# Edge messages weighted straight from PSUM, segment sums over two banks instead of three

## The chip, the cores and the metric

The kernel runs on one core of a Trainium2 chip. The metric is the device time of one execution in microseconds (us). The kernel before takes 1842.98 us, the median of 3 runs (1841.03 to 1844.25).

## The reference

One block of a graph transformer, on 6250 nodes of 256 features and 100000 edges sorted by target. The node features are normalised, then three parts are added: the input, a graph attention layer over the edges, and a "mix" branch (a linear attention with hyperbolic scalings). A feed-forward layer over half of the nodes follows. The change touches the attention layer alone, which is:

```python
hh = (x @ W).reshape(n, H, D)                      # H = 8 heads, D = 32
scores = leaky_relu(s_src[src] + s_dst[dst], 0.2)  # one per edge and head
m = segment_max(scores, dst)
e = exp(scores - m[dst])
denom = segment_sum(e, dst)
alpha = e / denom[dst]
msgs = hh[src] * alpha[:, :, None]
out = segment_sum(msgs, dst)
```

Everything is computed in fp32.

## The kernel before, in words

**Steps.** The edges are cut into 800 windows of 127 edges, and 16 windows (`NC`) make a step; there are 50 steps. A turn of the hardware loop, called a round below, holds four steps (q = 0 to 3); 12 full rounds and one of two steps do the edges. Row p of a window's tile is one edge, gathered from the node table by GpSimd (800 indirect DMAs) into `rows`, a ring of four steps in SBUF. A row holds, for each head, the score part, a 1 (whose sum is the denominator) and 32 features.

**What a step does.** TensorE picks the target's score parts (L2031, `dst_scores`) and VectorE adds them up as `edge`. TensorE turns them so that a row is one window and head (L2041, `turn_scores`, into `scT`), ScalarE copies the turned scores to SBUF (L1940), and VectorE scans them for a running maximum (L1836, L1839) and subtracts it (L1844). ScalarE takes the exponential (L1947, `weigh`), TensorE turns the weights back (L2047, `turn_weights`, into `wT`), and ScalarE copies them to SBUF (L1954, `copy_weights`, into `weight`). `wT` and `scT` are two halves of one PSUM bank, 5.

**Groups.** The 16 windows of a step are then taken in four groups of four (k = 0 to 3). For each group VectorE builds four one-hot matrices (L1853, `one_hot_sum`, into `S`, two sets in turn) and multiplies the gathered rows with the weights in place (L1864, `messages`). TensorE multiplies one-hot and rows (L2060, `sums`), one sum of 128x264 per window into a bank of PSUM, and ScalarE copies each sum back into the ring (L1961, `evict`). Sum n uses bank 3, 6 or 7 in turn (`z_of`), and waits by the semaphore `sum_out` until the sum that used its bank before has been copied out. After group 3 the step's sums are stored to HBM.

**The mix branch beside it.** The same loop carries the mix branch for blocks of 512 nodes. Its pieces lie in the slots between groups: each engine runs through four slots per step (`pe_slot`, `act_slot`, `dve_slot`), and calls the edge work of group k (`hook`) inside slot k. The order on each engine is the order of this code; there is no planner. Lines of it that matter here:
- step 0: ScalarE squares (L1419) which VectorE adds up (L1567), and the roots L1444 and L1447, which VectorE's scale computation L1594 waits for, as do TensorE's sums of group 2. TensorE's products are L1271, and L1409 takes them out of PSUM.
- step 2: ScalarE's squares L1464 of the attention's output, three in slot 2 behind the weights' copy and the fourth in slot 3 behind group 3 and L1471; VectorE adds them in L1567.
- step 3: the root L1453, then L1433 (square) and L1435 (relu or copy) take TensorE's products L1282 out of PSUM for the next block; L1587 and L1567 on VectorE use them, and L1435 frees the bank for the transposes L1261 of step 0.

The lines that the change touches:

Of the kernel before, what the change touches and what calls it, by code (L numbers as in the profile page):

```python
# [17 lines left out]
ACT = mybir.ActivationFunctionType  # L18

P = 128  # L20
# [4 lines left out]
H = 8  # L25
HD = D // H
ROW = HD + 2
TAB = H * ROW
SUM = H * (HD + 1)
# [4 lines left out]
NC = 16  # L34
# [1607 lines left out]
def edges_and_mix(nc, ctx, sem, L):  # L1642


    A, pb, ident, ones, sc = L["A"], L["pb"], L["ident"], L["ones"], L["sc"]
# [7 lines left out]
    small = L["Area"](L["rS"])  # L1653
# [5 lines left out]
    score, pre, top, w, edge = (small.take(P) for _ in range(5))  # L1659
# [2 lines left out]
    ends = small.take(2 * NC)  # L1662
    ends_pre, ends_top, ends_w = (small.take(2 * NC) for _ in range(3))
    end_w8 = small.take(H)
    weight = small.take(P)
    assert small.at <= 8600
    end_rows, end_sums = rows[0:2 * NC, 2, 0, :], rows[0:2 * NC, 3, 0, :]
    X, Y = pb[4], pb[5]
    Z = (pb[3][:, 0:SUM], pb[6][:, 0:SUM], pb[7][:, 0:SUM])
    z_of = [(q + c) % 3 for q in range(4) for c in range(NC)]  # L1670
    parts = X[:, 0:3 * NC * H].rearrange("p (t k h) -> p t k h", k=3, h=H)
    wT, scT = Y[:, 0:P], Y[:, P:2 * P]


    row_in = [Count(sem(f"row_in{q}"), NC, 16) for q in range(4)]
# [2 lines left out]
    st_built, parts_ready = Count(sem("st_built"), 4), Count(sem("parts_ready"), 4)  # L1678
    edge_ready, scT_ready, score_out = (Count(sem(n), 4) for n in ("edge_ready", "scT_ready", "score_out"))
    top_ready, shifted, hist_out, weighed = (Count(sem(n), 4) for n in ("top_ready", "shifted", "hist_out", "weighed"))  # L1680
    wT_ready, w_copied = Count(sem("wT_ready"), 4), Count(sem("w_copied"), 4)
    carry_in = [Count(sem(f"carry_in{k}"), 4, 16) for k in range(4)]
    S_built, msg_ready = Count(sem("S_built"), 16), Count(sem("msg_ready"), 16)
    summed, sum_out = Count(sem("summed"), 4 * NC), Count(sem("sum_out"), 4 * NC)
# [22 lines left out]
    with nc.Block() as block:  # L1707
# [100 lines left out]
        def _(v):  # L1808
            ch = Chain(v, dve2)
            vec = nc.vector  # L1810
# [46 lines left out]
            def messages(i, q, k):  # L1857

                if k == 0:
                    w_copied.wait(v, i, q + 1)  # L1860
                if not (isinstance(i, int) and i == 0 and q == 0):
                    carry_in[k].wait(v, i, q)
                m = values(rows[:, q % 4, 4 * k:4 * k + 4, :])
                vec.tensor_tensor(m, m, weight[:, 4 * k * H:4 * (k + 1) * H].unsqueeze(2).to_broadcast([P, 4 * H, HD + 1]),  # L1864
                                  ALU.mult).then_inc(msg_ready.sem, 1)

            O.vector(v, ch, st, parts)
# [61 lines left out]
            m = end_rows.rearrange("p (h r) -> p h r", r=ROW)[:, :, 1:ROW]  # L1929
# [4 lines left out]
        def _(s):  # L1934
            act = nc.scalar.activation

            def copy_scores(i, q):

                scT_ready.wait(s, i, q + 1)
                act(score[:, 1:P], scT[:, 1:P], ACT.Copy).then_inc(score_out.sem, 1)  # L1940

            def weigh(i, q):

# [1 line left out]
                first = isinstance(i, int) and i == 0 and q == 0  # L1945
                act(hist[:, bass.ds(4 * i + q, 1)], top[:, 1:2] if first else top[:, 0:1], ACT.Copy).then_inc(hist_out.sem, 1)
                act(w, w, ACT.Exp).then_inc(weighed.sem, 1)  # L1947

            def copy_weights(i, q):

                wT_ready.wait(s, i, q + 1)
                if not (isinstance(i, int) and i == 0 and q == 0):
                    msg_ready.wait(s, i, 4 * q)
                act(weight, wT, ACT.Copy).then_inc(w_copied.sem, 1)  # L1954

            def evict(i, q, k):

                for e in range(4):
                    c = 4 * k + e
                    summed.wait(s, i, q * NC + c + 1)  # L1960
                    act(rows[:, q, c, :].rearrange("p (h r) -> p h r", r=ROW)[:, :, 1:ROW],  # L1961
                        Z[z_of[q * NC + c]].rearrange("p (h r) -> p h r", h=H), ACT.Copy).then_inc(sum_out.sem, 1)

# [3 lines left out]
                MIX.act_b(s, 0, p)  # L1967
            copy_scores(0, 0)
            weigh(0, 0)
            copy_weights(0, 0)  # L1970

            def store_sums(i, q):

# [4 lines left out]
            def body(i):  # L1978
                for q in steps(i):
                    def hook(k):  # L1980
                        if k == 1 and before_end(i, q, 1):
                            copy_scores(i, q + 1)
                        evict(i, q, k)
                        if k == 2 and before_end(i, q, 1):
                            weigh(i, q + 1)
                            copy_weights(i, q + 1)
                        if k == 3:
                            store_sums(i, q)
                    MIX.act_slot(s, i, q, hook)
            all_turns(s, body)  # L1990
            def weigh_ends(k):
# [9 lines left out]
            act(end_sums.rearrange("p (h r) -> p h r", r=ROW)[:, :, 1:ROW],  # L2001
                Z[0][0:2 * NC, :].rearrange("p (h r) -> p h r", h=H), ACT.Copy).then_inc(end_chain, 1)
            s.wait_ge(MIX.fx_stored.sem, 16 * NB)
# [3 lines left out]
        def _(pe):  # L2007
# [28 lines left out]
            def turn_scores(i, q):  # L2036

                edge_ready.wait(pe, i, q + 1)
                if not (isinstance(i, int) and i == 0 and q == 0):
                    w_copied.wait(pe, i, q)  # L2040
                nc.tensor.transpose(scT, edge, ident[:, :]).then_inc(scT_ready.sem, 1)  # L2041

            def turn_weights(i, q):

                weighed.wait(pe, i, q + 1)
                score_out.wait(pe, i, q + 1)
                nc.tensor.transpose(wT, w, ident[:, :]).then_inc(wT_ready.sem, 1)  # L2047

            def sums(i, q, k):

# [41 lines left out]
            for q in (2, 3):  # L2092
# [3 lines left out]
            pe.wait_ge(end_chain, MESSAGES)  # L2096
            mm(Z[0][0:2 * NC, :], L["end_same"][0:2 * NC, :],
               end_rows.rearrange("p (h r) -> p h r", r=ROW)[:, :, 1:ROW], start=True, stop=True).then_inc(end_chain, 1)
# [521 lines left out]
```

## Time and profile before

| | us |
|---|---|
| median of 3 runs | 1842.98 |
| the profiled execution | 1841.24 |
| its span from first to last instruction | 1839.5 |
| VectorE busy in the span | 1511.4 (82%) |
| TensorE busy | 1496.0 (81%) |
| GpSimd busy | 1070.5 (58%) |
| ScalarE busy | 993.7 (54%) |

The loop over the edges lies between about 241 and 1420 us. Before it lies the projection of the nodes, behind it the sum over windows and the feed-forward layer, which the change doesn't touch. In the profile PE is TensorE's matmuls, PEld its weight loads, DVE is VectorE, ACT is ScalarE, POOL is GpSimd. A matmul in fp32 shows as two records, so four sums are "x8".

### The profile page before, as it was taken

Reading aid. Unit: us, or ns where it says so; the run is one execution under the profiler, and the core shown is the slowest. Engines: PE = TensorE matmul, PEld = TensorE weight load, DVE = VectorE, ACT = ScalarE, POOL = GpSimd, SP = SyncE. Lnnn points to the kernel's source line nnn. Section 1 sums busy time; section 2 is a strip of 40 time slices with the busy share of each in tenths; the row PEclk is TensorE's granted clock in tenths of the full one; section 3 lists DMA queues with packets and bytes.
Section 4 is the critical chain, followed back from the end, with each engine's and each line's share of the span. In section 5 each row is a group of like instructions: output and inputs, shape, how many; then the busy total and the mean of one; then the engine's idle time right before and its main releaser. Section 6 shows DMA issues by size and latency. Waiting matters only on the chain. (4 is left out here: it accounts for less than half of the span.)

```text
span 1839.5 us, 24778 instructions
## 1 busy us (share of the span) xinstructions
PE 1496.0 (81%) x5862; PEld 987.5 (54%) x5863; DVE 1511.4 (82%) x2804; ACT 993.7 (54%) x2197; POOL 1070.5 (58%) x960
## 2 busy tenths in 40 slices
PE   4577877888888888888888888888883499999998
PEld 3466345555545554555555555555552265656576
DVE  7356479898989898989898989898985898998977
ACT  2461644656565656565656565656464345455542
POOL 1325737777777777777777777777711764131300
PEclk9898879999999999999999999999987699999999
DMA  9753436676767676767676767676734331011104
GB/s 288 226 151 93 83 120 208 218 254 222 254 211 254 219 251 204 256 213 255 203 252 217 253 202 250 217 253 212 245 126 169 108 107 58 24 46 46 35 1 143
DMA packets 134381, 328.56 MB, mean 179 GB/s; under 512 B 27934, under 2 KB 89022, under 8 KB 127918
## 3 DMA queue, kind: packets, MB, share of 16 engines
q0 software_dynamic: 42384, 121.60, 22.7%
q10 hardware_dynamic: 21038, 125.88, 18.4%
q1 hardware_dynamic: 70896, 80.34, 13.8%
q8 instruction: 26, 0.43, 0.1%
q14 instruction: 37, 0.30, 0.1%
HBM read 193.80 MB, written 133.12 MB: 178 GB/s over the span
## 5 line engine op out<-in xcount | busy, mean ns | idle before, releaser
L1779 POOL DMA_INDIRECT ring<-table_d,src_sb x800 | 875.3, 1094 | 329.3 <-issue 236.9
L2060 PE MATMUL bank<-ring,rS 128*128 128x264 f32 x1600 | 446.0, 422 | 87.5 <-DVE ring L1864 44.1
L2060 PEld LDWEIGHTS bank<-ring,rS 128*128 128x128 f32 x1600 | 309.5, 203 | 235.0 <-issue 153.8
L1961 ACT ACTIVATE ring<-bank 128x264 f32<-128x264 f32 x800 | 302.1, 392 | 182.5 <-PE bank L2060 158.0
L1864 DVE TENSOR_TENSOR ring<-ring,rS 128x1056 f32<-128x1056 f32 x200 | 250.8, 1254 | 1.6 <-ACT rS L1954 1.5
L2535 PE MATMUL bank<-ring,sde 128*128 128x256 f32 x800 | 181.1, 384 | 9.0 <-ACT sde L2474 9.0
L1617 DVE RECIPROCAL r<-r 128x256 f32<-128x256 f32 x104 | 181.9, 1749 | 2.3
L2521 PE MATMUL bank<-sde,ring 128*128 128x512 f32 (+1 forms) x416 | 177.4, 584 | 6.1 <-ACT sde L2474 3.9
L1567 DVE TENSOR_TENSOR r<-r 128x512 f32<-128x512 f32 x169 | 117.0, 692 | 69.5 <-ACT r L1464 32.0
L2535 PEld LDWEIGHTS bank<-ring,sde 128*128 128x128 f32 x800 | 152.5, 193 | 37.1 <-ACT sde L2474 11.3
L1271 PE MATMUL bank<-r,rS 128*128 128x512 f32 x312 | 157.4, 629 | 1.5 <-DVE ring L674 0.7
L1853 DVE TENSOR_TENSOR rS<-iota_f,rank 128x512 f32<-128x512 f32 x200 | 137.8, 689 | 18.3 <-DVE rS L1895 9.0
L2521 PEld LDWEIGHTS bank<-sde,ring 128*128 128x128 f32 x416 | 79.7, 193 | 96.8 <-issue 92.5
L2031 PE MATMUL bank<-sd_nodes,rS 128*128 x800 | 113.3, 181 | 12.9 <-DVE rS L1817 3.9
L1409 ACT ACTIVATE r<-bank,rS 128x512 f32<-128x512 f32 x78 | 60.9, 780 | 98.9 <-PE bank L1271 79.7
L1330 PE MATMUL bank<-rS,r 128*128 128x256 f32 x416 | 105.8, 399 | 6.1 <-DVE r L1621 6.0
L2031 PEld LDWEIGHTS bank<-sd_nodes,rS 128*128 128x128 bf16 x800 | 72.1, 96 | 70.2 <-issue 8.3
L2219 POOL TENSOR_TENSOR ring<-ring,rS 128x1024 f32<-128x1024 f32 x9 | 22.9, 2550 | 136.1 <-ACT ring L2479 136.0
L1271 PEld LDWEIGHTS bank<-r,rS 128*128 128x128 f32 x312 | 60.6, 202 | 61.1 <-issue 57.2
L1330 PEld LDWEIGHTS bank<-rS,r 128*128 128x128 f32 x416 | 80.7, 201 | 19.8 <-DVE r L1621 7.1
L1282 PE MATMUL bank<-r,rS 128*128 128x512 f32 x156 | 78.9, 616 | 14.6 <-ACT r L1435 14.6
L884 PE MATMUL bank<-ring,sde 128*128 128x272 f32 x208 | 58.7, 443 | 30.6 <-ACT ring L767 30.6
(414 smaller groups left out, 2282.4 us busy)
## 6 DMA issues: line engine op xcount, KB each, us to landing
sums_d<-ring ACTq DMA_DIRECT2D x50, 2176.0 KB, 8.3
rS<-rel_dst_d SPq DMA_DIRECT2D x50, 512.0 KB, 3.9
ring<-table_d,src_sb POOLq DMA_INDIRECT x800
table_d<-sde ACTq DMA_DIRECT2D x13, 544.0 KB, 6.5
sde<-xT SPq DMA_DIRECT2D x13, 512.0 KB, 6.8
r<-x SPq DMA_DIRECT2D x13, 512.0 KB, 10.8
fx_d<-r ACTq DMA_DIRECT2D x13, 512.0 KB, 7.4
rS<-x SPq DMA_DIRECT2D x12, 512.0 KB, 3.6
```

The source lines that it names most:

```text
L1271: ins = self.nc.tensor.matmul(self.bank(n), self.wq[:, k, n * P:(n + 1) * P], self.hT[:, k, :], start=k == 0, stop=k == 1)
L1330: ins = self.nc.tensor.matmul(self.pb[1 + j // 2][:, (j % 2) * D:(j % 2 + 1) * D], self.ob[:, m, j * P:(j + 1) * P], self.wres[:, m, :], s ...
L1567: self.nc.vector.tensor_tensor(self.sq_sum, self.sq_sum, self.sq[:, m % 2, :], ALU.add).then_inc(added.sem, 1)
L1617: ch.do(self.nc.vector.reciprocal(half, half))
L1779: g_.indirect_dma_start(out=rows[:, q, c, :], out_offset=None, in_=L["table_d"], in_offset=bass.IndirectOffsetOnAxis(ap=src_sb[:, t:t + 1] ...
L1853: vec.tensor_tensor(S[:, u, :, :], iota_f[:, :].unsqueeze(1).to_broadcast([P, 4, P]), rank[:, bass.ds(i * 4 * NC + 4 * k, 4)].unsqueeze(2) ...
L1864: vec.tensor_tensor(m, m, weight[:, 4 * k * H:4 * (k + 1) * H].unsqueeze(2).to_broadcast([P, 4 * H, HD + 1]), ALU.mult).then_inc(msg_ready ...
L1961: act(rows[:, q, c, :].rearrange("p (h r) -> p h r", r=ROW)[:, :, 1:ROW], Z[z_of[q * NC + c]].rearrange("p (h r) -> p h r", h=H), ACT.Copy ...
L2031: ins = mm(X[:, e * 3 * H:(e + 1) * 3 * H], st[:, e, :], L["sd_nodes"][:, bass.ds(nts[e], 1), :], start=True, stop=True)
L2060: mm(Z[z_of[n]], S[:, k % 2, e, :], rows[:, q, c, :].rearrange("p (h r) -> p h r", r=ROW)[:, :, 1:ROW], start=True, stop=True)\
L2521: ins = mm(h_bank[m % 4][:, 0:w], w1[:, k, m * P:(m + 1) * P], xT[:, k, 0:w], start=k == 0, stop=k == 1)
L2535: ins = mm(pb[4 + j % 2][:, 0:D], h1[:, m, j * P:(j + 1) * P], w2[:, m, :], start=m == 0, stop=m == HC - 1)
```

## The change

Three edits. `messages` reads its weights from `wT` in PSUM and waits for the transpose itself (`wT_ready`); ScalarE's copy, its semaphore and the SBUF buffer are gone. Since the weights of a step are now read during the whole step, `wT` and `scT` exist twice, in bank 5 for even steps and bank 6 for odd ones, and the turn of a step's scores waits until the messages of two steps earlier have read theirs. Bank 6 no longer serves the sums, which go to banks 3 and 7 in turn.

```diff
-    weight = small.take(P)
-    X, Y = pb[4], pb[5]
-    Z = (pb[3][:, 0:SUM], pb[6][:, 0:SUM], pb[7][:, 0:SUM])
-    z_of = [(q + c) % 3 for q in range(4) for c in range(NC)]
+    X = pb[4]
+    Z = (pb[3][:, 0:SUM], pb[7][:, 0:SUM])
+    z_of = [c % 2 for q in range(4) for c in range(NC)]
-    wT, scT = Y[:, 0:P], Y[:, P:2 * P]
+    wT, scT = (pb[5][:, 0:P], pb[6][:, 0:P]), (pb[5][:, P:2 * P], pb[6][:, P:2 * P])
-    wT_ready, w_copied = Count(sem("wT_ready"), 4), Count(sem("w_copied"), 4)
+    wT_ready = Count(sem("wT_ready"), 4)
             def messages(i, q, k):
                 if k == 0:
-                    w_copied.wait(v, i, q + 1)
+                    wT_ready.wait(v, i, q + 1)
...
-                vec.tensor_tensor(m, m, weight[:, 4 * k * H:4 * (k + 1) * H].unsqueeze(2).to_broadcast([P, 4 * H, HD + 1]),
+                vec.tensor_tensor(m, m, wT[q % 2][:, 4 * k * H:4 * (k + 1) * H].unsqueeze(2).to_broadcast([P, 4 * H, HD + 1]),
                                   ALU.mult).then_inc(msg_ready.sem, 1)
             def copy_scores(i, q):
                 scT_ready.wait(s, i, q + 1)
-                act(score[:, 1:P], scT[:, 1:P], ACT.Copy).then_inc(score_out.sem, 1)
+                act(score[:, 1:P], scT[q % 2][:, 1:P], ACT.Copy).then_inc(score_out.sem, 1)
-            def copy_weights(i, q):
-                wT_ready.wait(s, i, q + 1)
-                if not (isinstance(i, int) and i == 0 and q == 0):
-                    msg_ready.wait(s, i, 4 * q)
-                act(weight, wT, ACT.Copy).then_inc(w_copied.sem, 1)
...
                         if k == 2 and before_end(i, q, 1):
                             weigh(i, q + 1)
-                            copy_weights(i, q + 1)
             def turn_scores(i, q):
                 edge_ready.wait(pe, i, q + 1)
-                if not (isinstance(i, int) and i == 0 and q == 0):
-                    w_copied.wait(pe, i, q)
-                nc.tensor.transpose(scT, edge, ident[:, :]).then_inc(scT_ready.sem, 1)
+                if q > 1:
+                    msg_ready.wait(pe, i, 4 * (q - 1))
+                else:
+                    msg_ready.wait_before(pe, i, 4 * (4 + q - 1))
+                nc.tensor.transpose(scT[q % 2], edge, ident[:, :]).then_inc(scT_ready.sem, 1)
             def turn_weights(i, q):
...
-                nc.tensor.transpose(wT, w, ident[:, :]).then_inc(wT_ready.sem, 1)
+                nc.tensor.transpose(wT[q % 2], w, ident[:, :]).then_inc(wT_ready.sem, 1)
```

The order of the engines' work stays, but for the copy that goes. On TensorE, in step 0 before its group 3, the turned weights (first row), two mix products and the four sums of the group read in the kernel before:

```order
L2047 MATMUL bank5<-ident,rS 128x128 [waits score_out,weighed]
L1320 MATMUL bank0<-r1,ones 128x512 [waits o1,diag]
L1271 MATMUL bank1<-r1,rS 128x512 [waits mm_out]
L1271 MATMUL bank1<-r1,rS 128x512
L2060 MATMUL bank3<-ring,rS 128x264 [waits sum_out,msg_ready,S_built]
L2060 MATMUL bank6<-ring,rS 128x264 [waits sum_out]
L2060 MATMUL bank7<-ring,rS 128x264 [waits sum_out]
L2060 MATMUL bank3<-ring,rS 128x264 [waits sum_out]
```

The same place of the changed kernel, where the sums are L2052 and the turn is L2039:

```order
L2039 MATMUL bank6<-ident,rS 128x128 [waits score_out,weighed]
L1320 MATMUL bank0<-r1,ones 128x512 [waits o1,diag]
L1271 MATMUL bank1<-r1,rS 128x512 [waits mm_out]
L1271 MATMUL bank1<-r1,rS 128x512
L2052 MATMUL bank3<-ring,rS 128x264 [waits sum_out,msg_ready,S_built]
L2052 MATMUL bank7<-ring,rS 128x264 [waits sum_out]
L2052 MATMUL bank3<-ring,rS 128x264 [waits sum_out]
L2052 MATMUL bank7<-ring,rS 128x264 [waits sum_out]
```

The first bank now comes back at the third sum of the group instead of the fourth. On ScalarE, around the end of group 2 in step 0, the rows before are the exponential's three, the copy of the weights, the square, the next product and the first two evictions of group 3:

```order
L1946 ACTIVATE rS<-rS 128x1 [waits shifted]
L1947 ACT_TABLE_LOAD
L1947 ACTIVATE rS<-rS 128x128
L1954 ACTIVATE rS<-bank5 128x128 [waits msg_ready,wT_ready]
L1419 ACTIVATE r1<-r1 128x512 [waits mm_out]
L1409 ACTIVATE r1<-bank1,rS 128x512 [waits mm_ready]
L1961 ACTIVATE ring<-bank3 128x8x33 [waits summed]
L1961 ACTIVATE ring<-bank6 128x8x33 [waits summed]
```

In the changed kernel they are:

```order
L1945 ACTIVATE rS<-rS 128x1 [waits shifted]
L1946 ACT_TABLE_LOAD
L1946 ACTIVATE rS<-rS 128x128
L1419 ACTIVATE r1<-r1 128x512 [waits mm_out]
L1409 ACTIVATE r1<-bank1,rS 128x512 [waits mm_ready]
L1953 ACTIVATE ring<-bank3 128x8x33 [waits summed]
L1953 ACTIVATE ring<-bank7 128x8x33 [waits summed]
```

The copy and both of its waits are gone; the square follows the exponential at once.

## Rows read from the trace of the kernel before

**Rows 1.** Busy time by window, us: (x) instructions, TensorE clock, DMA share, GB/s.

```profile
core 0: us, PE busy (x) PEld busy (x) DVE busy (x) ACT busy (x) POOL busy (x), PEclk, DMA share, GB/s
241.00:1420.00 1179.00, 965.17 (x3858) 627.80 (x3858) 1013.73 (x1653) 704.49 (x1697) 831.02 (x760) 0.94 0.66 221
...
670.00:674.00 4.00, 3.64 (x14) 3.15 (x13) 3.96 (x7) 0.67 (x2) 3.23 (x3) 0.50 0.80 276
```

**Rows 2.** VectorE's waits, 250 to 1400 us: total us, times, longest.

```profile
DVE r L1567 <- ACT r L1464: 29.4, 24, 1.4
DVE r L1587 <- ACT r L1435: 22.8, 12, 2.2
...
DVE r L1567 <- ACT r L1419: 4.6, 3, 1.6
```

**Rows 3.** VectorE's timeline, one round: start, duration, [idle before <- what ended it].

```profile
614.37 0.69 DVE L1587 TENSOR_TENSOR r<-r 128x512 f32<-128x512 f32 x1 [1.78 <-ACT r L1435]
...
619.85 0.69 DVE L1567 TENSOR_TENSOR r<-r 128x512 f32<-128x512 f32 x1 [0.30 <-ACT r L1433]
...
631.17 0.17 DVE L1594 TENSOR_SCALAR rS<-rS 128x8 f32<-128x8 f32 x1 [1.48 <-ACT rS L1447]
...
642.55 0.69 DVE L1567 TENSOR_TENSOR r<-r 128x512 f32<-128x512 f32 x1 [0.23 <-DVE r L1617]
...
684.14 1.42 DVE L1567 TENSOR_TENSOR r<-r 128x512 f32<-128x512 f32 x2 [1.38 <-ACT r L1464]
...
688.45 0.73 DVE L1567 TENSOR_TENSOR r<-r 128x512 f32<-128x512 f32 x1 [1.12 <-ACT r L1464]
```

**Rows 4.** Groups of VectorE instructions by line and shape: busy us, mean ns | idle before.

```profile
L1864 DVE TENSOR_TENSOR ring<-ring,rS 128x1056 f32<-128x1056 f32 x200 | 250.8, 1254 | 1.6 <-ACT rS L1954 1.5
...
L1567 DVE TENSOR_TENSOR r<-r 128x512 f32<-128x512 f32 x169 | 117.0, 692 | 69.5 <-ACT r L1464 32.0 <-ACT r L1419 25.8 <-ACT r L1433 3.7
...
L1581 DVE TENSOR_TENSOR r<-r,bank 128x512 f32<-128x512 f32 x52 | 35.3, 679 | 3.2 <-DVE rS L1632 1.9 <-PE bank L1292 1.2
...
L1825 DVE TENSOR_TENSOR rS<-ring,bank 128x128 f32<-128x128 f32 x50 | 19.5, 390 | 3.9 <-PE bank L2031 3.5
```

**Rows 5.** Timeline, a group that TensorE paces: first and third matmul record, three evictions.

```profile
652.85 0.48 PE L2060 MATMUL bank<-ring,rS 128*128 128x264 f32 x1 [1.49 <-DVE ring L1864]
...
653.39 0.39 PE L2060 MATMUL bank<-ring,rS 128*128 128x264 f32 x1
...
653.60 0.39 ACT L1961 ACTIVATE ring<-bank 128x264 f32<-128x264 f32 x1 [1.42 <-PE bank L2060]
...
654.04 0.39 ACT L1961 ACTIVATE ring<-bank 128x264 f32<-128x264 f32 x1
...
654.93 0.39 ACT L1961 ACTIVATE ring<-bank 128x264 f32<-128x264 f32 x1
```

**Rows 6.** Timeline, two groups 3 that ScalarE holds (steps 3 and 2).

```profile
615.49 0.39 PE L2060 MATMUL bank<-ring,rS 128*128 128x264 f32 x1
...
617.30 0.49 PE L2060 MATMUL bank<-ring,rS 128*128 128x264 f32 x1 [0.31 <-ACT ring L1961]
...
618.05 0.39 ACT L1961 ACTIVATE ring<-bank 128x264 f32<-128x264 f32 x1 [0.23 <-PE bank L2060]
...
683.00 1.60 PE L2060 MATMUL bank<-ring,rS 128*128 128x264 f32 x6
```

**Rows 7.** ScalarE's timeline, the same round: exponential, square, evictions, copy of the weights.

```profile
612.27 0.31 ACT L1947 ACTIVATE rS<-rS 128x128 f32<-128x128 f32 x1
...
613.25 0.59 ACT L1433 ACTIVATE r<-bank 128x512 f32<-128x512 f32 x1
...
639.34 1.57 ACT L1961 ACTIVATE ring<-bank 128x264 f32<-128x264 f32 x4
...
641.48 0.63 ACT L1419 ACTIVATE r<-r 128x512 f32<-128x512 f32 x1 [0.57 <-ACT ring L1961]
...
682.80 0.28 ACT L1954 ACTIVATE rS<-bank 128x128 f32<-128x128 f32 x1 [2.31 <-issue]
...
684.53 0.94 ACT L1961 ACTIVATE ring<-bank 128x264 f32<-128x264 f32 x3
```

More of the change, by code:

```diff
@@ L1969, in _ @@
             weigh(0, 0)
-            copy_weights(0, 0)
             def store_sums(i, q):
```

## The prediction

> **What bounds the kernel now.** I read the windows of the middle stretch first, then the engine waits, then the timelines of one round. A "round" is four steps of 16 edge windows (one turn of the loop), each step has four "groups" of four segment sums, and groups are called 0 to 3 as in the code. Between 241 and 1420 us VectorE works 1014 of 1179 us, TensorE 965, GpSimd 831, ScalarE 704 [rows 1]. So VectorE is the fullest, but TensorE is nearly as full, and VectorE's idle time is not spread evenly: it is a few waits per round, always for ScalarE [rows 2]. The reader is to see there that they return with nearly the same length once per round (12 waits for L1435) or twice (24 for L1464); L1419 has only 3. One round on VectorE's timeline shows their places [rows 3]: 1.78 us before L1587 (late in step 3), 0.30 before the last square sum (start of step 0), 1.48 before the scales L1594 (step 0), no wait for ScalarE at 642.55, 1.38 and 1.12 around the end of step 2. A round lasts about 92 us (not quite 13 of them lie in the 1179). So the time of the loop is VectorE's own work plus these waits, and a change on TensorE or ScalarE counts exactly as far as it moves the ScalarE instruction that ends one of them. I price one round at those places and multiply by the 12 passages from one round to the next.
>
> **Part 1: messages read PSUM.** 200 multiplications of 1254 ns [rows 4]. The nearest rows with a PSUM operand are L1581 (679 ns, 128x512) against L1567 (692 ns, the same shape, SBUF alone): no dearer. The other end is L1825, 390 ns for 128x128 with one PSUM and one ring operand. The two rows without PSUM give (1254 - 692) / (1056 - 512) = 1.03 ns per element, so 692 - 384 x 1.03 = 295 ns for 128: L1825 is 0.10 us dearer, though its ring operand is read with gaps, which alone may explain it. Bounds: -0.01 to +0.10 us x 200 = -3 to +19 us. I take 0, by the row of the larger shape, which reads contiguous runs as the messages do.
> The Trainium skill (VectorE: DVE Perf Modes, the TRN2 errata) gives 120 fixed cycles for a PSUM source against 58 for SBUF at 0.96 GHz. By that rule, as an estimate, 65 ns x 200 = 13 us would be added. The trace's 679 against 692 ns speaks against it.
>
> **Part 2: ScalarE's copy of the weights goes.** 50 copies, and with them what they wait for. In step 3 the copy makes L1433 start at 613.25; the Exp before it ends at 612.27 + 0.31 = 612.58 [rows 7], so L1433 can come 0.67 us earlier, and VectorE's 1.78 us wait ends with L1433's partner L1435. In step 2 the copy stands at 682.80 after 2.31 us of idleness [rows 7], waiting for messages still using the old copy, and three squares (L1464) queue behind it, for which VectorE then waits 1.38 us. That wait goes. Late next is the fourth L1464, behind the evictions of group 3 (the 1.12 us wait at 688.45). In step 0 what stands behind the copy is a square whose sum VectorE takes later without a wait; I count nothing. The first copy, before the loop, gives back some 0.4 us once (its 0.28 and a handover).
> TensorE's turn of the scores now waits for messages of two steps ago instead of the copy; those are a whole step (over 20 us) old, cost 0. Behind it on TensorE's queue are the row sums and the group 1 sums, and nothing there is held.
>
> **Part 3: two banks.** This is the dear one. The sums run at 0.445 us each (evictions at 654.04 and 654.93, two apart). The eviction starts 0.75 us after a sum whose weight load is exposed (652.85 to 653.60) and 0.65 after one whose load was hidden (653.39 to 654.04); it takes 0.39, and the exposed start costs the next sum 0.10 (0.54 to the next instead of 0.44) [rows 5]. When a sum waits for an eviction, it starts about 0.05 after the eviction's end and its load is exposed, which puts 0.75 between the sum at 617.30 and its eviction at 618.05 [rows 6].
> With three banks the fourth sum needs the first eviction: 0.65 + 0.39 + 0.05 = 1.09 us, while its turn comes at 3 x 0.445 = 1.34: no wait. With two banks the third sum needs it, and its turn comes at 0.89: a wait of 0.20, plus 0.10 for the exposed load. So a group that TensorE paces costs **+0.30 us**, on TensorE and on the eviction of its last sum alike. Where ScalarE is late and starts its first eviction at A, the last sum before started at A + 0.45 and its eviction at A + 1.20; now the third sum starts at A + 0.45, the fourth at A + 1.00, its eviction at A + 1.65 to 1.75: up to **+0.55**. At half clock (0.50 in 670 to 674 [rows 1]) a sum's pitch is 0.88 us and nothing waits.
> Most of the 200 groups have slack behind them, because TensorE waits for messages next. Those without slack are in one chain from step 3 to step 0.
>
> **One round, step by step** (shifts against the times of before, TensorE and ScalarE being in a chain):
> - Step 3, groups 1 and 2: the evictions of group 1 precede ScalarE's root, its L1435 releases TensorE's next products and these precede group 2, and the Exp follows. Exp +0.60. L1433 without the copy: +0.60 - 0.67 = -0.07, so L1587 comes at 614.30.
> - Step 3, group 3: sums start at 615.49 + 0.60 = 616.09, their first eviction could start at 616.74. Before, it started at 617.30 - 0.05 - 0.39 = 616.86, because ScalarE was late; now ScalarE is free 0.07 earlier, at 616.79. The fourth sum starts at 617.78, its eviction at 618.42 instead of 618.05 [rows 6]: +0.37. Behind it stand L1433 and L1435, whose end gives VectorE its square sum at 619.85 and TensorE the bank for its transposes: both +0.37.
> - Step 0, groups 0 and 1, TensorE continuously busy between: +0.30 each. Evictions of group 1 end at +0.97; square, table load and roots follow, so L1594 comes at 631.17 + 0.97.
> - Step 0, group 2: +0.30 again up to the Exp and the products behind it (+1.27). Group 3, ScalarE late: evictions start at 639.34 + 1.27 = 640.61, and the last starts 1.65 later, at 642.26, instead of 639.34 + 1.57 - 0.39 = 640.52: +1.73. The square L1419 of 641.48 then ends at 643.84; VectorE, at 642.55 before, would be ready at 643.52 and waits until 643.87: +1.32 in all [rows 3, 7].
> - Steps 1 and 2: TensorE catches up, since it waits for messages there. Group 2 of step 2 is +0.30, the freed L1464 starts early enough all the same. Group 3 starts at 683.30 instead of 683.00, but its evictions no longer wait until 684.53 for the squares: first at 684.05, last 1.65 later at 685.7, where it was before (684.53 + 1.20) [rows 6, 7]. So the 1.38 us that go before the first square sum come back before L1567 at 688.45: 0.
>
> Sum: +1.32 us x 12 = +15.8 us; the short last round about +0.9 (groups 0 and 1 of its step 0), the opening -0.4: **+16.3 us**. The profiled execution took 1841.24 us (span 1839.5), 1.7 below the median of the runs. 1841.24 + 16.3 = 1857.5 us.
>
> **Rivals.**
> - *The third sum hardly waits, and the copy is worth its place* (faster). It needs a bank to be free earlier than I read, or TensorE to absorb 0.30 per group. Then step 3 gains 0.67 at L1587 and about 0.5 remains at L1594; in step 2 the evictions of group 3 start at 683.75 instead of 684.53, are paced by the sums again and end 0.6 us earlier, before the fourth L1464. 1.1 us x 12 = -13: 1828 us. It decides below a cost of about 0.1 us per group. For it: 0.445 us of pitch against 0.39 of eviction looks balanced. Against: the bank's whole turn is 1.19 us from an exposed start, over 0.89. 15%.
> - *Both cancel.* The chain from step 3 to step 0 has more slack than I see, because ScalarE's other waits there are VectorE's. Gain and loss of 0.5 to 1 us per round: 1840 to 1847 us. 12%.
> - *The clock.* TensorE falls to half clock after idling (rows 1 have such a stretch). In three rounds a stretch of this kind lies in step 0 and costs 4.6 us in three waits for L1419, 1.5 each [rows 2]; in the others it doesn't. More gaps between sums could bring it into all 12: 9 x 1.5 = +14, giving 1871 us; or remove the three: -5, within my range. 8%. The Trainium skill (TensorE: Matmul & The Clock Gate, the section on psum-queue depth-cycling) tells of small idle gaps between groups that cycle through banks making the clock swing. The gaps here would be 0.2 us at a time, against the long ones after which the trace shows the fall, so I give it little.
> - *PSUM reads are dear.* By L1825's 0.10 us, up to +19 us on top, half of it lost in the existing waits: about 1867 to 1876 us. 5%.
>
> **How the numbers follow.** 60% for the forecast, with its own range 1848 to 1867: a cost per group between 0.2 and 0.45, and ±5 for the clock. 0.2% of 1843 us is 3.7 us, about what runs can tell apart; so "same" is 1839.3 to 1846.7. Slower: 60 + 8 + 5 = 73%. Same: 12%. Faster: 15%. The range reaches from 1838 (leaving out the faster rival, 14%) to 1874 (leaving out some 4%).
>
> **What would show it.** In the profile after: the sums' evictions take 2.0 to 2.2 us from first start to last end of a group instead of 1.73; TensorE's idle time before sums, ended by ScalarE, appears about 200 times at 0.2 us. VectorE's wait before L1587 is about 1.4 us, before L1594 about 2.1 us, before the square sum in step 0 a new one of 0.3 us for L1419; the double wait of 1.38 + 1.12 becomes one of about 2.5 us. Messages stay at 1.24 to 1.26 us. A round grows by 1.3 us. I am wrong if TensorE's third sum doesn't wait, if messages exceed 1.3 us, or if L1594 comes no later after the messages of step 3 than before.

## The result

The changed kernel takes 1866.4 us (median of 4 runs, 1864.5 to 1869.8) against 1842.0 us before (4 runs, 1838.1 to 1844.3). The ratio is 1.0137, 95% interval 1.0114 to 1.0160: slower by 24.4 us, between 21 and 29. The forecast was 1857.5 us, slower by 16.3 us against the profiled execution.

On the page of the profile after, the five engines have the same counts of instructions but for the 50 copies of ScalarE. Its span is 1864.6 us, 25.1 longer:

```profile
PE 1532.9 (82%) x5862; PEld 964.5 (52%) x5863; DVE 1510.5 (81%) x2804; ACT 985.8 (53%) x2147; POOL 1028.8 (55%) x960
...
L2052 PE MATMUL bank<-ring,rS 128*128 128x264 f32 x1600 | 473.4, 423 | 92.4 <-DVE ring L1863 39.6
L1953 ACT ACTIVATE ring<-bank 128x264 f32<-128x264 f32 x800 | 307.1, 390 | 295.5 <-PE bank L2052 277.4
...
L1863 DVE TENSOR_TENSOR ring<-ring,bank 128x1056 f32<-128x1056 f32 x200 | 249.4, 1247 | 1.1 <-PE bank L2039 1.1
```

VectorE is as busy as before (1510.5 against 1511.4), so the loss is all waiting. The message takes 1247 ns with its PSUM operand, 7 ns less than in [rows 4]. The 800 evictions are as long as before, but ScalarE now waits 277 us for the sums, against 158. The row of before:

```profile
L1961 ACT ACTIVATE ring<-bank 128x264 f32<-128x264 f32 x800 | 302.1, 392 | 182.5 <-PE bank L2060 158.0
```

The group of waits below answers to [rows 2] (VectorE, 250 to 1420 us: total, times, longest):

```profile
DVE rS L1594 <- ACT rS L1447: 29.1, 13, 3.9
DVE r L1567 <- ACT r L1464: 27.9, 12, 2.4
DVE r L1567 <- ACT r L1433: 20.7, 12, 2.5
DVE r L1587 <- ACT r L1435: 18.4, 12, 1.7
DVE rS L1628 <- ACT rS L1453: 13.8, 12, 1.6
DVE r L1567 <- ACT r L1419: 9.4, 11, 2.4
```

L1464's waits are half as many and twice as long, as forecast. L1435's fell from 22.8 to 18.4. L1433 rose from 3.7 to 20.7 and L1419 from 4.6 to 9.4. L1433 has a longest wait of 2.5 us and a mean of 1.7, so it has two sizes; that is taken up below.

One wait of the list is in neither [rows 2] nor the forecast: VectorE's L1628 in step 3, for ScalarE's root L1453. It is in every round, some 8 us before L1587. In total it rose from 12.5 to 13.8 us, and in a short round from 0.60 to 0.98. So the fall at L1587 is not all a gain: VectorE also comes there later. From L1628 to L1587 it is 7.35 us now (800.19 to 807.54) and was 7.84 (606.53 to 614.37 in [rows 3]), with nearly these lengths in every round. In the two kernels below that have two banks and the copy it is 8.1 to 8.3. So two banks add 0.3 to 0.5 us there, and the copy's absence takes off 0.8 to 0.9. The wait's row in the view of [rows 2], and the instruction before and after:

```profile
DVE rS L1628 <- ACT rS L1453: 12.5, 12, 2.1
```

```profile
606.53 0.16 DVE L1628 TENSOR_TENSOR rS<-rS 128x4 f32<-128x4 f32 x1 [0.60 <-ACT rS L1453]
...
800.19 0.16 DVE L1628 TENSOR_TENSOR rS<-rS 128x4 f32<-128x4 f32 x1 [0.98 <-ACT rS L1453]
```

One short round on VectorE's timeline, the places of [rows 3] in the same order (start, duration, idle before):

```profile
790.50 0.69 DVE L1567 TENSOR_TENSOR r<-r 128x512 f32<-128x512 f32 x1 [2.36 <-ACT r L1464]
...
807.54 0.69 DVE L1587 TENSOR_TENSOR r<-r 128x512 f32<-128x512 f32 x1 [1.48 <-ACT r L1435]
813.52 0.69 DVE L1567 TENSOR_TENSOR r<-r 128x512 f32<-128x512 f32 x1 [0.80 <-ACT r L1433]
825.45 0.30 DVE L1594 TENSOR_SCALAR rS<-rS 128x8 f32<-128x8 f32 x1 [2.16 <-ACT rS L1447]
837.27 0.69 DVE L1567 TENSOR_TENSOR r<-r 128x512 f32<-128x512 f32 x1 [0.54 <-ACT r L1419]
```

For [rows 5], ScalarE's evictions of a group that TensorE paces (start, time of the merged rows, xcount, idle before):

```profile
733.89 0.83 ACT L1953 ACTIVATE ring<-bank 128x264 f32<-128x264 f32 x2 [0.40 <-PE bank L2052]
735.08 0.84 ACT L1953 ACTIVATE ring<-bank 128x264 f32<-128x264 f32 x2 [0.36 <-PE bank L2052]
```

Its sums on TensorE are the first row below. The third row is group 3 of the same step, which ScalarE begins late and which answers to the 639.34 row of [rows 7]:

```profile
733.14 2.35 PE L2052 MATMUL bank<-ring,rS 128*128 128x264 f32 x8 [1.63 <-ACT rS L1447]
735.33 1.31 PE L2021 MATMUL bank<-sd_nodes,rS 128*128 x8
...
740.44 1.05 PE L2052 MATMUL bank<-ring,rS 128*128 128x264 f32 x4
741.75 1.16 PE L2052 MATMUL bank<-ring,rS 128*128 128x264 f32 x4 [0.26 <-ACT ring L1953]
742.75 1.03 PE L2021 MATMUL bank<-sd_nodes,rS 128*128 x8
```

TensorE's rows of before at the same two places, late group first:

```profile
638.46 2.03 PE L2060 MATMUL bank<-ring,rS 128*128 128x264 f32 x8
640.32 1.19 PE L2031 MATMUL bank<-sd_nodes,rS 128*128 x8
...
652.85 2.04 PE L2060 MATMUL bank<-ring,rS 128*128 128x264 f32 x8 [1.49 <-DVE ring L1864]
654.73 1.16 PE L2031 MATMUL bank<-sd_nodes,rS 128*128 x8
```

The evictions now come in pairs: the third starts 1.19 us after the first (733.89 to 735.08), where two evictions lay 0.89 apart in [rows 5] (654.04 to 654.93). TensorE goes on 2.19 us after the group's start (733.14 to 735.33) where it was 1.88 (652.85 to 654.73 before), and 2.31 us in the late group (740.44 to 742.75) where it was 1.86 (638.46 to 640.32 before): +0.31 and +0.45. This is so all over the loop: in 182 of the 200 groups the third eviction starts 1.18 to 1.20 us after the first. The forecast expected some 200 waits of TensorE for ScalarE of 0.2 us each; the list of waits has only 44 (24 before), because the rows of successive matmuls overlap, which hides most of a gap of this size.

**Where the 25.1 us of the span lie.** Three marks can be read from VectorE's timelines: the first and the last L1594 (one per round) and the first instruction of the next stage (L2251 before, L2243 after).

| | before | after | difference |
|---|---|---|---|
| first L1594 | 258.5 | 257.8 | -0.7 |
| first to last L1594 (12 rounds) | 1107.1 | 1127.4 | +20.4 |
| last L1594 to next stage | 48.9 | 49.1 | +0.1 |
| next stage to the end | 425.0 | 430.3 | +5.3 |

So the three stretches up to the end of the edge loop give 19.8 us. The last 5.3 lie in code that the change doesn't touch; in eleven of the kernels below, whose code is the same there, this stretch took 427.8 to 431.0 us. So 430.3 is usual, and it is the profiled execution of before that was short there (425.0). But that execution lies within 1 us of the median of before, so what it saved at the end it had lost earlier: three kernels below that are as fast as before and differ little from it reached the next stage at 1410 to 1414 us, where it took 1414.5. So the change probably costs between 20 and 24 us up to the end of the loop; the one pair of profiles doesn't say more closely.

The 20.4 us are not spread evenly over the 12 rounds. The first two rounds give 2.8 and 3.7 us, the next nine 12.3 together (1.37 each), the last 1.6.

### The profile page after: what moved, and what is told of

It reads as the page before. It is cut to its first block and busy times, and to the rows that moved or that the text cites. A ratio compares the mean times of both kernels' runs of the same rounds, so it can differ in the third digit from the quotient of the medians.

```text
span 1864.6 us, 24698 instructions
## 1 busy us (share of the span) xinstructions
PE 1532.9 (82%) x5862; PEld 964.5 (52%) x5863; DVE 1510.5 (81%) x2804; ACT 985.8 (53%) x2147; POOL 1028.8 (55%) x960
## 5 line engine op out<-in xcount | busy, mean ns | idle before, releaser
L1778 POOL DMA_INDIRECT ring<-table_d,src_sb x800 | 831.4, 1039 | 389.4 <-issue 233.1
L2052 PE MATMUL bank<-ring,rS 128*128 128x264 f32 x1600 | 473.4, 423 | 92.4 <-DVE ring L1863 39.6
L1953 ACT ACTIVATE ring<-bank 128x264 f32<-128x264 f32 x800 | 307.1, 390 | 295.5 <-PE bank L2052 277.4
L2052 PEld LDWEIGHTS bank<-ring,rS 128*128 128x128 f32 x1600 | 281.6, 199 | 294.2 <-issue 138.4
L1863 DVE TENSOR_TENSOR ring<-ring,bank 128x1056 f32<-128x1056 f32 x200 | 249.4, 1247 | 1.1 <-PE bank L2039 1.1
L1567 DVE TENSOR_TENSOR r<-r 128x512 f32<-128x512 f32 x169 | 117.0, 692 | 83.3 <-ACT r L1464 30.7
L2021 PE MATMUL bank<-sd_nodes,rS 128*128 x800 | 119.2, 182 | 13.4 <-DVE rS L1816 3.9
L1409 ACT ACTIVATE r<-bank,rS 128x512 f32<-128x512 f32 x78 | 60.8, 780 | 91.6 <-PE bank L1271 75.6
```

The costliest lines, as they stand in the source:

```text
L1567: self.nc.vector.tensor_tensor(self.sq_sum, self.sq_sum, self.sq[:, m % 2, :], ALU.add).then_inc(added.sem, 1)
L1778: g_.indirect_dma_start(out=rows[:, q, c, :], out_offset=None, in_=L["table_d"], in_offset=bass.IndirectOffsetOnAxis(ap=src_sb[:, t:t + 1] ...
L1863: vec.tensor_tensor(m, m, wT[q % 2][:, 4 * k * H:4 * (k + 1) * H].unsqueeze(2).to_broadcast([P, 4 * H, HD + 1]), ALU.mult).then_inc(msg_re ...
L2021: ins = mm(X[:, e * 3 * H:(e + 1) * 3 * H], st[:, e, :], L["sd_nodes"][:, bass.ds(nts[e], 1), :], start=True, stop=True)
L2052: mm(Z[z_of[n]], S[:, k % 2, e, :], rows[:, q, c, :].rearrange("p (h r) -> p h r", r=ROW)[:, :, 1:ROW], start=True, stop=True)\
```

## The experiments

The theory: two banks cost, because a bank's turn (0.65 to 0.75 us from a sum's start to its eviction's start, 0.39 of eviction, 0.05 back to TensorE) is longer than two sums; the missing copy gives back a part. The rivals: reading PSUM costs, or TensorE's clock.

**Two banks alone.**

```diff
-    Z = (pb[3][:, 0:SUM], pb[6][:, 0:SUM], pb[7][:, 0:SUM])
-    z_of = [(q + c) % 3 for q in range(4) for c in range(NC)]
+    Z = (pb[3][:, 0:SUM], pb[7][:, 0:SUM])
+    z_of = [c % 2 for q in range(4) for c in range(NC)]
```

> The kernel before with one edit: the segment sums rotate over banks 3 and 7, ScalarE's copy of the weights stays and messages read SBUF. Theory (the two banks cost, the copy's absence gives something back): slower than the changed kernel, since each group costs 0.3 us and the 0.67 us after the exponential of step 3 are not given back: about +2.3 to +2.9 us a round, 1870 to 1877 us. TensorE waits for ScalarE's evictions about 200 times more than before. Rival (reading the weights from PSUM is what costs): near 1845 to 1850 us, much below the changed kernel.

1884.5 us, ratio 1.0244 (1.0186 to 1.0303): slower than the changed kernel, as the theory says, but by more than it says. First to last L1594 takes 1144.4 us, +37.4 on before. So the two banks cost 37 us in the loop, and the changed kernel's other edits give 17 of them back. How much of either is the clock comes below.

**PSUM reads with the copy kept.** The changed kernel with `copy_weights` back, with its waits, and its target read by nobody. It has the turned weights in two banks by the step, as the changed kernel has; otherwise it differs from the kernel with two banks alone in where messages read:

```diff
                 if k == 0:
-                    wT_ready.wait(v, i, q + 1)
+                    w_copied.wait(v, i, q + 1)
...
+                act(weight, wT[q % 2], ACT.Copy).then_inc(w_copied.sem, 1)
```

> The changed kernel with ScalarE's copy of the weights put back where it was, with its waits, its result read by nobody: messages still read PSUM, but wait for the copy. It differs from the two-bank kernel with SBUF weights only in where messages read. Theory (reading PSUM costs nothing): the same as that kernel, rounds of 95.6 us, 1880 to 1885 us. Rival (PSUM reads cost 0.1 us each, or give something): 20 us more, or less than 1875.

1884.0 us, ratio 1.0214 (1.0166 to 1.0262), loop 1144.7 us: the same as with two banks alone, 0.3 us apart. Where messages read costs nothing; all the 17 us come from the absence of the copy and of its waits.

**Two buffers for the copy, three banks.**

```diff
-    weight = small.take(P)
+    weight = (small.take(P), small.take(P))
...
-                if not (isinstance(i, int) and i == 0 and q == 0):
-                    msg_ready.wait(s, i, 4 * q)
-                act(weight, wT, ACT.Copy).then_inc(w_copied.sem, 1)
+                if q > 1:
+                    msg_ready.wait(s, i, 4 * (q - 1))
+                else:
+                    msg_ready.wait_before(s, i, 4 * (4 + q - 1))
+                act(weight[q % 2], wT, ACT.Copy).then_inc(w_copied.sem, 1)
```

> The kernel before with one edit: ScalarE copies the weights into two SBUF buffers by the step's parity, so the copy no longer waits for the messages of the step before; three banks stay. Theory: the wait of 2.3 us before the copy in step 2 goes, three squares come 2 us earlier, the evictions of group 3 start 0.7 us earlier, and VectorE's two waits for L1464 shrink from 2.5 to about 1.9 us in sum: -0.6 us x 12 = -7, 1835 us. Rival (the copy's wait hid behind TensorE's chain altogether): 1842 us.

Ratio 1.0003 (0.9969 to 1.0036): no gain. The wait did shrink as expected, from 1.38 + 1.12 to 1.96 us in this round, whose L1594 rows stand 90.8 us apart, against 91.4 in a short round before:

```profile
902.15 0.17 DVE L1594 TENSOR_SCALAR rS<-rS 128x8 f32<-128x8 f32 x1 [1.57 <-ACT rS L1447]
...
958.89 0.69 DVE L1567 TENSOR_TENSOR r<-r 128x512 f32<-128x512 f32 x1 [1.96 <-ACT r L1464]
...
992.92 0.17 DVE L1594 TENSOR_SCALAR rS<-rS 128x8 f32<-128x8 f32 x1 [1.50 <-ACT rS L1447]
```

But that was the only such round. The others took 92.1 to 93.5 us, with a second half-clock stretch in each, in step 0 or step 3; before, four of the ten rounds between the first and the last are without one. The gain of 0.6 us per round was lost to the clock.

**One bank.** `Z = (pb[3][:, 0:SUM],)`, `z_of` all zero.

> The kernel before with all sums in bank 3. Theory (a bank's turn from an exposed start is 0.75 + 0.39 + 0.05 = 1.19 us): evictions of a group come 1.19 us apart instead of 0.445, a group takes 2.2 us more, and TensorE, whose round is 80% full, becomes the bound: +25 to +35 us a round, 2150 to 2260 us. Rival (the turn is shorter than I read): evictions less than 1.1 us apart.

2332 us, above the 2260 expected, rounds of 123 to 138 us. The mean granted clock of this kernel is 0.847, which the expectation hadn't priced; what the clock makes of the 72 us is not shown. What the run was for is exact (ScalarE, one group):

```profile
817.52 0.39 ACT L1961 ACTIVATE ring<-bank 128x264 f32<-128x264 f32 x1
818.71 0.39 ACT L1961 ACTIVATE ring<-bank 128x264 f32<-128x264 f32 x1 [0.80 <-PE bank L2060]
819.90 0.39 ACT L1961 ACTIVATE ring<-bank 128x264 f32<-128x264 f32 x1 [0.80 <-PE bank L2060]
821.10 0.39 ACT L1961 ACTIVATE ring<-bank 128x264 f32<-128x264 f32 x1 [0.80 <-PE bank L2060]
```

A bank's turn is 1.19 us, the sum of the three terms read with three banks.

**Shorter evictions, with two banks and with three.** Only the first four heads' columns are evicted, so the other heads' sums are left out.

```diff
-                    act(rows[:, q, c, :]...[:, :, 1:ROW], Z[...]..., ACT.Copy)
+                    act(rows[:, q, c, :]...[:, 0:H // 2, 1:ROW], Z[...]...[:, 0:H // 2, :], ACT.Copy)
```

> The changed kernel with ScalarE evicting only the first half of each sum's columns, so an eviction takes about 0.28 instead of 0.39 us; the sums of the other heads are left out of the result. Theory (a bank's turn of 0.65 + eviction + 0.05 against 0.89 for two sums): the third sum waits about 0.09 instead of 0.20 us, a group costs 0.2 instead of 0.3, and where ScalarE is late the fourth sum comes 0.1 earlier; plain rounds 92.0 instead of 92.6, 1866 - 7 = 1859 us. Rival (the wait is a fixed handover and not the eviction): 1866 us.

> The kernel before (three banks) with the halved evictions, as the control for the changed kernel with them; the sums of the other heads are left out of the result. Theory: with three banks the sums pace the evictions, so a shorter eviction gives only its own end, 0.11 us earlier at the three or four places that VectorE waits for: 0.4 us a round, 1838 us; so most of the 24 us that halving gave with two banks was the bank's turn. Rival: ScalarE's time as such was what halving freed: 1820 us.

With two banks 1841.9 us, ratio to before 0.9996 (0.9970 to 1.0022), so 24 us less than the changed kernel. With three banks 1.0000 (0.9971 to 1.0029): nothing. An eviction takes 281 ns instead of 390. The pairs come closer (ScalarE, changed kernel with halved evictions):

```profile
608.89 0.28 ACT L1953 ACTIVATE ring<-bank 128x132 f32<-128x132 f32 x1 [0.17 <-PE bank L2052]
609.33 0.28 ACT L1953 ACTIVATE ring<-bank 128x132 f32<-128x132 f32 x1 [0.16 <-PE bank L2052]
609.97 0.28 ACT L1953 ACTIVATE ring<-bank 128x132 f32<-128x132 f32 x1 [0.36 <-PE bank L2052]
```

Third after first 1.08 us, 0.11 less than 1.19.

By the medians, ScalarE's time is worth nothing with three banks and the whole loss with two. The pair is a less clean control than that, because the clock differs: with three banks and short evictions every one of the ten rounds between the first and the last has a half-clock stretch in step 0 or step 3, where before four have none. Rounds that have one such stretch took 91.6 to 92.2 us, against 92.7 to 92.9 before, so shorter evictions give 0.7 to 1.1 us a round there too, and the clock takes it back. With two banks a round without such a stretch fell by 1.6, from 92.6 to 91.0. So the bank's turn is worth roughly the difference, 0.5 to 0.9 us a round, which is near the 0.6 expected; the rest of the 24 us is ScalarE's earlier ends and the clock. That is why the size was missed threefold (7 us expected, 24 measured).

**Idle work on TensorE, one place.** Transposes of the identity ahead of the wait for the scores of step 3, in the changed kernel and in the kernel before:

```diff
+                if q in (3,):
+                    for _ in range(14):
+                        nc.tensor.transpose(scT[q % 2], ident[:, :], ident[:, :])
                 edge_ready.wait(pe, i, q + 1)
```

> The changed kernel with 14 idle transposes of the identity on TensorE in step 2, ahead of its wait for the scores, where it is idle for 2.7 us just before the half-clock stretch of each round. Theory of the clock: the stretch follows the idling, so it goes; the group 1 sums then take 2.2 instead of 3.9 us, the chain to the fourth L1464 is 1.6 us shorter, and the rounds with a second stretch (94.9 instead of 92.6 us) become rarer: 1866 - 20 to - 30, about 1840 us. Rival: the stretch has another cause or only moves, 1862 to 1870 us.

> The kernel before with 16 idle transposes at the same place, where it is idle for 3.5 us. Theory of the clock: as above, 1.5 us a round from the chain and up to 1.4 us in every second round: 1842 - 20 to - 27, about 1819 us. Rival: no effect, 1842 us.

1.0145 (1.0066 to 1.0224) and 0.9998 (0.9964 to 1.0031) of before: no effect in either. TensorE of the kernel before with the idle work:

```profile
665.04 1.91 PE L2042 MATMUL bank<-ident 128*128 128x128 f32 x16
668.68 0.33 PE L2044 MATMUL bank<-ident,rS 128*128 128x128 f32 x1 [1.73 <-DVE rS L1830]
...
671.02 3.22 PE L2063 MATMUL bank<-ring,rS 128*128 128x264 f32 x8 [1.19 <-DVE ring L1864]
674.03 2.44 PE L1330 MATMUL bank<-rS,r 128*128 128x256 f32 x8
676.83 2.04 PE L2063 MATMUL bank<-ring,rS 128*128 128x264 f32 x8 [0.36 <-DVE ring L1864]
```

The half clock came later and was shorter, so it does depend on what TensorE did before: in windows of 2 us the granted clock is below full speed from 670 to 676 us here, and from 668 to 678 in the kernel before. But it wasn't prevented. And it costs nothing there: the group 2 sums wait for VectorE's messages (0.36) even so.

**Idle work in six places.** In the changed kernel, and in the kernel with three banks and two copies. The sixth place is that of the experiment before, with 10 transposes; `fill_root` has 10 as well:

```diff
+                if (q, k) in ((3, 1), (1, 2), (1, 3), (2, 1)):
+                    for _ in range(8):
+                        nc.tensor.transpose(Z[z_of[n]][:, 0:P], ident[:, :], ident[:, :])
                 S_built.wait(pe, i, 4 * q + k + 1)
...
+            self.fill_root(i)
             self.root.wait(pe, i, 1)
```

> The changed kernel with idle transposes (8 to 10) on TensorE at six places of a round where it waits 1 to 3 us: before group 1 and the scores' turn of the end of step 2 and of step 3, before groups 2 and 3 of step 1, and before the root in step 0. Theory (half clock after idling makes the rounds of 94.9 us): those rounds go and all last 92.6: 5 rounds of 12, -10 us, 1856 us. Rival (these stretches don't follow TensorE's idling): five or more long rounds as before, 1866 us.

> The kernel with three banks and two SBUF buffers for the copied weights, with the same idle transposes. Its plain round was 90.8 us and nearly all of its rounds were 92.1 to 93.5, with a half-clock stretch. Theory: with the stretches gone all rounds take 90.8, 1842 - 17 = 1825 us. Rival: they stay, 1840 us.

1884.8 us, ratio 1.0202 (1.0141 to 1.0263), and 1848.8 us, 1.0040 (1.0017 to 1.0062): both missed. Half-clock stretches remained in both, at other places. In the changed kernel VectorE's wait for L1433 was still 2.5 us in some rounds. So idle work of this amount doesn't decide about the clock, and it adds its own time; what does decide stays open.

**Roots ahead of the evictions.** ScalarE's `act_roots` of step 0 moved before `evict` of group 1, in both kernels:

```diff
                         if k == 1 and before_end(i, q, 1):
                             copy_scores(i, q + 1)
+                        if k == 1 and q == 0:
+                            MIX.act_roots(s, i)
                         evict(i, q, k)
```

> The kernel before with ScalarE's roots of step 0 (table load, L1444, L1447) ahead of its evictions of group 1 instead of behind them and the square. Theory (VectorE's wait before L1594 is that chain's length): the roots end about 1.8 us earlier, so the 1.5 us wait goes; the evictions come 2.2 us later and TensorE's fourth sum waits for them, which costs its next product, 0 to 1 us of it seen: -0.5 to -1.5 us a round, 1824 to 1836 us. Rival: the late evictions cost as much, 1842 us.

> The changed kernel with the same order of the roots. Theory: its wait before L1594 is 2.1 us; but with two banks the third sum already waits for the late evictions, 1.5 to 2 us of TensorE time in the chain to L1419 and the group 3 sums: between -1.5 and +0.5 us a round, 1848 to 1872 us. Rival: as in the kernel with three banks.

With three banks 1838.9 us, ratio 0.9985 (0.9960 to 1.0010): not to be told from before. VectorE's timeline of that kernel has no wait before the scales any more, and two new ones behind (L1417 is the square L1419, L1565 the square sum):

```profile
821.17 0.69 DVE L1565 TENSOR_TENSOR r<-r 128x512 f32<-128x512 f32 x1 [1.39 <-ACT r L1417]
828.13 0.69 DVE L1565 TENSOR_TENSOR r<-r 128x512 f32<-128x512 f32 x1 [2.12 <-ACT r L1417]
```

This round has a half-clock stretch in step 0. In a round without one the two new waits are 1.4 and 0.4 us, and it takes 91.3 us, against 91.4 before: the late evictions give the gain back. With two banks the same two waits are 2.9 and 3.3 us and the kernel takes 1878.4 us, above the range I gave: a late eviction costs more where a bank comes back sooner. No version tried beats the kernel before by more than the runs can tell.

## Why the prediction was right, and where not

**PSUM reads cost nothing: right.** 1247 against 1254 ns, and the pair of kernels that differ in this alone lie 0.3 us apart in the loop. The Trainium skill (VectorE: DVE Perf Modes, the TRN2 errata) gives a PSUM source 62 cycles more than SBUF, 13 us by my estimate; both measurements contradict it for this operation, in fp32 with one operand in each memory, and they decide.

**The price of two banks: right where a round is short.** The forecast per group was +0.30 and, in the late group of step 0, +0.46; the trace has +0.31 and +0.45. At VectorE's places:

| wait of VectorE, us | before | forecast | after |
|---|---|---|---|
| L1464, step 2 | 1.38 + 1.12 | 2.5 | 2.36 |
| L1628, step 3 | 0.60 | not listed | 0.98 |
| L1587, step 3 | 1.78 | 1.4 | 1.48 |
| L1567, start of step 0 | 0.30 | 0.7 | 0.80 |
| L1594, step 0 | 1.48 | 2.1 | 2.16 |
| L1567 for L1419, step 0 | none | 0.3 | 0.54 |

A short round took 92.6 us (825.45 less 732.85) against 91.4 before: +1.2, where 1.32 were forecast. The chain from step 3 to step 0 is there as described, and the gain of step 2 came back before the fourth L1464 as described. Only the statement that the waits of [rows 2] are all that count was incomplete, by the wait of L1628; it moved little of the sum: counted from the round's L1594, L1587 comes 0.1 us later than before, and the forecast had 0.3.

**What failed: the multiplication by 12.** I priced the round without a half-clock stretch in its chain, and treated the clock as a rival with small weight and small change (8%). Between the first and the last L1594 I forecast 12 x 1.32 = 15.8 us, and 20.4 came. Of these 4.6 us, 3.8 lie in the first two rounds (6.4 against 2.6). I had also counted three rounds with a stretch, those in which VectorE waits for L1419; three more had one in step 3, where it waits for L1453 (2.1 us instead of 0.6), the wait that I hadn't listed. VectorE at the same place as the 0.80 above, in another round:

```profile
628.36 0.73 DVE L1567 TENSOR_TENSOR r<-r 128x512 f32<-128x512 f32 x1 [2.50 <-ACT r L1433]
```

TensorE's clock ahead of it, by windows (the third number from the end):

```profile
608.00:612.00 4.00, 3.48 (x9) 2.16 (x10) 3.73 (x7) 2.38 (x7) 2.35 (x3) 0.77 0.61 210
612.00:616.00 4.00, 3.92 (x10) 1.73 (x8) 2.35 (x8) 3.81 (x8) 3.02 (x4) 0.81 0.48 122
...
620.00:624.00 4.00, 4.00 (x7) 1.70 (x7) 3.18 (x5) 1.88 (x5) 3.09 (x3) 0.57 0.71 213
```

The trace has more on this. In each kernel of the table below every round has half clock in step 2. The rounds between the first and the last differ by how many further stretches they have, read from the granted clock in windows of 2 us (length in us, number of rounds in brackets):

| kernel | none | one | two |
|---|---|---|---|
| before | 91.3 to 91.4 (4) | 92.7 to 92.9 (6) | |
| changed | 92.6 (5) | 94.3 (1) | 94.9 to 95.0 (3) |
| two banks alone | | | 95.6 to 95.8 (10) |
| changed, with the copy | | 95.0 (2) | 95.6 to 96.5 (8) |
| before, two buffers for the copy | 90.8 (1) | 92.1 to 92.2 (7) | 93.4 to 93.5 (2) |
| before, short evictions | | 91.6 to 92.2 (7) | 92.8 to 93.4 (3) |
| changed, short evictions | 91.0 (2) | 92.4 to 92.7 (8) | |

One round of the changed kernel, its second, has three and took 96.5 us. So before, a long round is long by 1.4 us and has one stretch, in step 0 or step 3. After, a long round has mostly two, both in the chain of step 3 into step 0, where group 3 and the products before it stand, and is long by 2.3. The rows of L1594 that bound such rounds, before (815.25 to 908.11, one stretch) and in the changed kernel with the copy (95.0 us with one, then 95.7 with two):

```profile
815.25 0.17 DVE L1594 TENSOR_SCALAR rS<-rS 128x8 f32<-128x8 f32 x1 [1.52 <-ACT rS L1447]
...
908.11 0.17 DVE L1594 TENSOR_SCALAR rS<-rS 128x8 f32<-128x8 f32 x1 [1.56 <-ACT rS L1447]
```

```profile
651.57 0.28 DVE L1594 TENSOR_SCALAR rS<-rS 128x8 f32<-128x8 f32 x1 [2.19 <-ACT rS L1447]
...
746.59 0.29 DVE L1594 TENSOR_SCALAR rS<-rS 128x8 f32<-128x8 f32 x1 [2.17 <-ACT rS L1447]
...
842.25 0.27 DVE L1594 TENSOR_SCALAR rS<-rS 128x8 f32<-128x8 f32 x1 [2.19 <-ACT rS L1447]
```

The Trainium skill (TensorE: Matmul & The Clock Gate, the section on psum-queue depth-cycling) expects small gaps between groups that cycle through banks to make the clock swing more. For the change as a whole the trace hardly shows that: the mean granted clock of the two profiled executions is 0.932 and 0.930, and TensorE was at half clock for 112 of the loop's 1107 us before and for 120 of 1127 after. With two banks alone it was 161 of 1144 us, at a mean of 0.917, so that kernel would fit it, though no run separates the gaps from the rest. Why the stretches come where they do, and why the copy makes more of them, stays open.

**The prices of the banks and of the copy: right between like rounds.** The medians seem to say that I had both too cheap: 37 us in the loop for the two banks, where 16.3 and 0.67 x 12 make 24, and 17 us for the copy, where 0.67 x 12 makes 8. The table says that most of the difference is the clock. With one stretch, a round with two banks and the copy takes 95.0 us against 92.9 before: +2.1, where 1.32 and 0.67 make 2.0. With two stretches, the copy costs about 0.7 (95.6 to 95.8 against 94.9 to 95.0), where I had 0.67; the time from L1628 to L1587, which hardly differs between long and short rounds, has 0.8 to 0.9. Beyond that, with the copy all of these rounds have one or two stretches, and without it half have none. The forecast knew nothing of this. That the changed kernel came out with about as many long rounds as the kernel before, so that the sum came near, is luck.

**The rest of the 24.4 us** between the medians is not assigned. The pair of profiles puts 5.3 us behind the loop, in code that is the same and that took 425.0 to 431.0 us in the kernels tried, but the end of a single execution can't account for a difference of medians.

## What to carry to other kernels

Before taking a PSUM bank from a rotation, add up one bank's turn: from the matmul's start to its eviction's start, the eviction, and the way back; here 1.19 us against 0.89 for two sums and 1.34 for three, so that the third bank was just enough and the second is not. Price it only where a chain has no slack behind it, follow that chain across engines to the wait it ends, and check for a half-clock stretch in the chain before multiplying one round by their number. An instruction that an engine has time for (a copy of 0.28 us, four in a round) can still cost more than its length when it stands in such a chain with waits of its own: 0.7 us a round between rounds with the same clock, 1.4 with what the clock added. And compare two kernels' rounds only where their clock is alike: a gain of 0.6 to 1.1 us a round vanished here in two kernels because more rounds had a stretch at half clock.

## What the runs showed of the hardware

- A sum that waited, for messages (652.85 in the kernel before) or for a bank (617.30), has its eviction 0.75 us after its start, against 0.65 for one that follows another, and the next sum starts 0.54 instead of 0.44 us after it. The weight load of such a sum starts with it (652.84 and 617.30); in the others it runs ahead.
- Evictions that ScalarE is behind with follow one another at 0.27 us (616.85, 617.12, 617.39 in the kernel before) though each takes 0.39: they overlap. A wait for one eviction therefore costs 0.39, a backlog of them 0.27 each.
- Filling TensorE's idle time with 1.9 us of transposes shortened a half-clock stretch (four sums took 3.2 us in it, 3.9 before), and didn't remove it; in six places it didn't either. At half clock the evictions of a group follow one another at 0.88 us (673.20, 674.08, 674.96 in the kernel before), at full clock at 0.445.
